# Dense sampling: the weighing of nine taps dealt out in three threes around the spreads

## The chip, the cores and the metric

The kernel runs on one core of one Trainium2 chip. The metric is the device time of one execution in microseconds (us). Five engines work beside each other, each in its own order, and meet at semaphores: TensorE (PE; its weight loads are shown apart as PEld), VectorE (DVE), ScalarE (ACT), GpSimd (POOL) and SyncE (SP), which here only issues transfers.

## The reference, cut to what matters

Four convolution blocks follow each other, each of the form `x = x + block(groupnorm(x))`, on x of 8 images, 32 channels, 128 by 128 pixels. The change is in the last one, a deformable convolution of nine taps: every tap t of every pixel reads the image at a place shifted by its own offsets (bilinear), the nine samples are weighed by a 32 by 32 matrix each, added up, and scaled by a mask:

```python
sampled = (1.0 - wy1f) * ((1.0 - wx1f) * g00 + wx1f * g01) + wy1f * ((1.0 - wx1f) * g10 + wx1f * g11)
sampled = sampled.reshape(B, C, K2, Ho * Wo)
wk = weight.reshape(O, C, K2)
out = jnp.einsum('bckp,ock->bop', sampled, wk).reshape(B, O, Ho, Wo)
out = out * mod.mean(axis=1, keepdims=True) + bias[None, :, None, None]
```

## The kernel before, in words

The eight images are worked in two groups of four (4 images by 32 channels fill the 128 partitions). Where the offsets are small, a group's last block is done by `Dense.run`: it goes over the 128 rows in 32 steps of four rows. Step u does three things at once, each engine in an order that is written out by hand:

- it prepares the coefficients ("hats") of rows u + 1. `spread_y` and `spread_x` (matmuls of line L2211, four to a call, two pairs) copy offsets over the partitions into PSUM; half 0 has taps 0 to 3, half 1 taps 4 to 7, `spread_last` the ninth tap and the mask. ACT keeps the y half in SBUF (`keep_y`, L2284), then DVE multiplies the x half onto it (`products`, L2332, one instruction for each pair).
- it samples rows u: six rounds of `sample` (matmuls of L2261), each emptied from PSUM by ACT (`copy_samples`, L2304).
- it weighs the samples of rows u - 1 with the nine matrices (`weigh`, matmuls of L2273, four matmuls a tap), and DVE scales the sum (`finish`: L2343 out of PSUM, then L2346 adds the residual). SP then stores the rows (L2397).

The y half and x half of a pair use the same PSUM banks, so the second y half must wait until DVE has read the first products out, pair by pair; and round 1 of `sample` takes the banks in which `weigh` has added up, so it must wait until `finish` has read them:

```python
# spread_y, i == 1:
pe.wait_ge(self.main_ready, 4 * u + pair + 1)    # counted up by L2332
# sample, i == 1:
pe.wait_ge(self.scale_done, u)                   # counted up by L2343
```

PE's order in a step is: `spread_y` half 0, `weigh` taps 0 to 2, `spread_x` half 0, `weigh` taps 3 to 8, `spread_y` half 1, `sample` 0 and 1, `spread_x` half 1, `sample` 2 and 3, `spread_last`, `sample` 4 and 5. DVE's order is: `turn_patches` (L2325), the two products of half 0, `finish` of rows u - 1, the two products of half 1, `clip_y` (L2312, 512 wide, SBUF to SBUF), `product_last` (L2337, counts up `hat_ready`, for which the next step's first `spread_y` waits), `clip_x` (L2312). POOL works on the patches (`stage`: L2184 and L2185, then L2191 and L2192; `keep_even`: L2199) and, once the store of rows u - 1 has landed, on the residual (`restore`, L2206), behind which L2184 and L2185 of the next patches stand. A fp32 matmul shows as two records in the trace: 24 records of L2273 are three taps, 48 are six, and 8 of L2211 are one call of a half.

Of the kernel before, what the change touches and what calls it, by code (L numbers as in the profile page):

```python
# [677 lines left out]
class TileConv:  # L678
# [14 lines left out]
    def run(self, pe, used, between):  # L693


        end = self.taps * self.units
        for at in range(end + self.LAG * (GI - 1)):
            for b in range(GI):
                if not 0 <= at - self.LAG * b < end:
                    continue  # L700
                u, t = divmod(at - self.LAG * b, self.taps)
                n = GI * u + b
                r = slice(C * b, C * b + C)
                dy, dx = divmod(t, 3)
                if t == 0 and n >= len(self.acc):
                    pe.wait_ge(used, n - len(self.acc) + 1)
                for q in range(4):
                    r0 = PAD + self.row_of(u, q) + dy - 1
                    ins = pe.matmul(self.bank(n)[C * q:C * q + C, :], self.w[r, t, :],  # L709
                                    self.xn[r, r0:r0 + 3 * self.row_step + 1:self.row_step, PAD + dx - 1:PAD + dx - 1 + W],  # L710
                                    start=(t == 0), stop=(t == self.taps - 1))
                if t == self.taps - 1:
                    ins.then_inc(self.conv_done, 1)
            between(at)
# [1160 lines left out]
K2 = 9  # L1875
# [218 lines left out]
K2 = 9  # L2094
# [8 lines left out]
class Dense:  # L2103
# [279 lines left out]
    def run(self):  # L2383


        with ExitStack() as ctx:  # L2386
            block = ctx.enter_context(self.nc.Block())

            @block.sync
            def _(sp):  # L2390
                for u in range(NB4):
                    if u + 2 < NB4:
                        sp.wait_ge(self.mod_spread, u + 1)
                        self.load(sp, u + 2)
                    if u >= 1:
                        sp.wait_ge(self.out_done, u)
                        sp.dma_start(self.out_v[:, 4 * u - 4:4 * u, :], self.xr[(u - 1) % 2][:, :, :]).then_inc(self.stored[(u - 1) % 2], 16)  # L2397
                sp.wait_ge(self.out_done, NB4)
                sp.dma_start(self.out_v[:, H - 4:H, :], self.xr[(NB4 - 1) % 2][:, :, :]).then_inc(self.stored[(NB4 - 1) % 2], 16)
                for slot in range(2):  # L2400
                    sp.wait_ge(self.stored[slot], 16 * (NB4 // 2))

            @block.gpsimd
            def _(pool):
                pool.memset(self.hat[1][:, :, :, W:PC], 0.0).then_inc(self.pads_cleared, 1)
                self.restore(pool, 0)
                for u in range(1, NB4):
                    if u + 1 < NB4:
                        self.stage(pool, u + 1)
                    self.keep_even(pool, u)  # L2410
                    self.restore(pool, u)

            @block.tensor
            def _(pe):
                for u in range(NB4):
                    more = u + 1 < NB4
                    if more:
                        self.spread_y(pe, u + 1, 0)
                    if u > 0:
                        self.weigh(pe, u - 1, range(0, 3))  # L2420
                    if more:
                        self.spread_x(pe, u + 1, 0)
                    if u > 0:
                        self.weigh(pe, u - 1, range(3, K2))
                    if more:
                        self.spread_y(pe, u + 1, 1)
                    self.sample(pe, u, 0)
                    self.sample(pe, u, 1)
                    if more:
                        self.spread_x(pe, u + 1, 1)  # L2430
                    self.sample(pe, u, 2)
                    self.sample(pe, u, 3)
                    if more:
                        self.spread_last(pe, u + 1)
                    self.sample(pe, u, 4)
                    self.sample(pe, u, 5)
                self.weigh(pe, NB4 - 1, range(K2))

            @block.scalar
            def _(act):  # L2440
                act.wait_ge(self.pads_cleared, 1)
                for u in range(NB4):
                    more = u + 1 < NB4
                    if more:
                        self.keep_y(act, u + 1, 0)
                        self.keep_odd(act, u + 1)
                        self.keep_y(act, u + 1, 1)
                    for i in range(4):
                        self.copy_samples(act, u, i)
                    if more:  # L2450
                        self.keep_last(act, u + 1)
                    for i in range(4, SG):
                        self.copy_samples(act, u, i)

            @block.vector
            def _(dve):
                for u in range(NB4):
                    more = u + 1 < NB4
                    if more:
                        self.turn_patches(dve, u + 1)  # L2460
                        self.products(dve, u + 1, 0)
                    if u > 0:
                        self.finish(dve, u - 1)
                    if more:
                        self.products(dve, u + 1, 1)
                    if u + 2 < NB4:
                        self.clip_y(dve, u + 2)
                    if more:
                        self.product_last(dve, u + 1)
                    if u + 2 < NB4:  # L2470
                        self.clip_x(dve, u + 2)
                self.finish(dve, NB4 - 1)
# [76 lines left out]
```

## Time and profile before

| what | us |
|---|---|
| median of three runs | 3009.36 (3006.67 to 3010.37) |
| the profiled execution | 3010.58 |
| its span, first to last instruction | 3008.7 |
| PE busy | 2446.1 (81%) |
| DVE busy | 1773.9 (59%) |
| ACT busy | 1529.5 (51%) |
| POOL busy | 1027.2 (34%) |

A busy share is a mean over all four blocks. The span is what the sums below are made against; the execution's own time lies 1.9 us above it.

### The profile page before, as it was taken

To read this page: it belongs to the slowest core of one execution; us is meant where nothing else is said; L and a number is where in the kernel's file an instruction comes from. 1 tells how busy PE (TensorE), PEld (TensorE's weight loads), DVE (VectorE), ACT (ScalarE), POOL (GpSimd) and SP (SyncE) were. 2 spreads that over 40 slices of the span, in tenths; PEclk is the share of its full clock that TensorE was granted. 3 is DMA by queue.
4 is the path that set the end of the run, shared out by engine and by line. 5 is a ranking of instruction groups with operands and counts; after the bars stand their busy time and mean duration, and the time that the engine had idled before them with its cause. 6 is when DMAs were issued, how large, how long until landed. Compare 5 with 4: busy or idle time off the path is not lost. (4 is left out here: it accounts for less than half of the span.)

```text
span 3008.7 us, 98681 instructions
## 1 busy us (share of the span) xinstructions
PE 2446.1 (81%) x44813; PEld 1582.0 (53%) x44813; DVE 1773.9 (59%) x2823; ACT 1529.5 (51%) x1757; POOL 1027.2 (34%) x740
## 2 busy tenths in 40 slices
PE   1675993739999839999999917599996589999998
PEld 1673442527777615455555515377774344555555
DVE  5895656335555475567667661455554745666764
ACT  1222554235555444567666642255555345667665
POOL 0331000035555310355555300455552204554552
PEclk7897996869999959799999958799998688999999
DMA  1677722011111122111221130111113121211221
GB/s 34 169 203 140 110 31 112 3 39 31 27 31 27 32 111 72 55 63 66 67 69 63 53 120 11 35 34 31 27 27 120 31 73 52 69 63 66 67 70 40
DMA packets 219789, 191.42 MB, mean 64 GB/s; under 512 B 77037, under 2 KB 170785, under 8 KB 218785
## 3 DMA queue, kind: packets, MB, share of 16 engines
q1 hardware_dynamic: 219360, 185.02, 22.3%
q8 instruction: 353, 5.78, 0.8%
q14 instruction: 76, 0.61, 0.1%
HBM read 119.96 MB, written 65.01 MB: 61 GB/s over the span
## 5 line engine op out<-in xcount | busy, mean ns | idle before, releaser
L2211 PE MATMUL dense_banks<-dense_arena,kept_spread_yx 32*128 32x512 f32 x2432 | 477.8, 665 | 16.7 <-ACT dense_arena L2284 5.0
L1499 ACT ACTIVATE snake_samp<-snake_s 128x1024 f32<-128x1024 f32 x320 | 321.0, 1023 | 301.6 <-PE snake_s L1429 301.5
L2332 DVE TENSOR_TENSOR dense_arena<-dense_banks,dense_arena 128x1024 f32<-128x1024 f32 x256 | 301.5, 1219 | 245.3 <-PE dense_banks L2211 245.3
L1562 DVE TENSOR_SCALAR snake_hat<-snake_spread 128x1024 f32<-128x1024 f32 x256 | 301.4, 1219 | 207.4 <-PE snake_spread L1407 207.4
L2284 ACT ACTIVATE dense_arena<-dense_banks 128x1024 f32<-128x1024 f32 x256 | 248.6, 1021 | 264.7 <-PE dense_banks L2211 260.2
L1429 PE MATMUL snake_s<-snake_hat,snake_xt 64*64 64x128 f32 x10240 | 338.0, 275 | 19.3 <-ACT snake_samp L1499 19.1
L2261 PEld LDWEIGHTS dense_banks<-dense_arena 64*64 64x64 f32 x11264 | 266.9, 133 | 145.3 <-ACT dense_arena L2304 94.4
L2304 ACT ACTIVATE dense_arena<-dense_banks 128x864 f32<-128x864 f32 (+1 forms) x384 | 299.2, 834 | 65.7 <-PE dense_banks L2261 65.5
L1429 PEld LDWEIGHTS snake_s<-snake_hat,snake_xt 64*64 64x64 f32 x10240 | 285.6, 134 | 85.6 <-issue 42.2
L2261 PE MATMUL dense_banks<-dense_arena 64*64 64x108 f32 x11264 | 307.8, 257 | 0.5
L2273 PE MATMUL dense_banks<-dense_arena,kept_w_dcn 64*64 64x264 f32 x4608 | 285.0, 388 | 3.6 <-ACT dense_arena L2304 3.6
L709 PE MATMUL dense_banks<-xn,kept_w_off 32*32 32x512 f32 x4608 | 184.8, 642 | 125.9 <-PEq L53 111.8
L2273 PEld LDWEIGHTS dense_banks<-dense_arena,kept_w_dcn 64*64 64x64 f32 x4608 | 164.2, 133 | 160.6 <-ACT dense_arena L2304 52.4
L1444 PE MATMUL snake_s<-snake_samp,kept_w_dsc 64*64 64x256 f32 x4096 | 247.5, 380 | 0.2
L2211 PEld LDWEIGHTS dense_banks<-dense_arena,kept_spread_yx 32*128 32x128 f32 x2432 | 161.5, 189 | 153.6 <-issue 75.0
L1407 PE MATMUL snake_spread<-snake_rw,kept_spread_y 32*128 32x256 f32 x2048 | 152.4, 413 | 94.3 <-DMA snake_rw<-steps 84.2
L709 PE MATMUL snakeoff_acc<-xn,kept_w_off 32*32 32x512 f32 x3072 | 119.8, 637 | 116.4 <-PEq L53 116.4
L709 PEld LDWEIGHTS dense_banks<-xn,kept_w_off 32*32 32x32 f32 x4608 | 109.9, 107 | 197.9 <-issue 153.2
L1367 POOL TENSOR_TENSOR snake_step<-xn 128x1240 f32<-128x1240 f32 (+1 forms) x64 | 176.2, 2753 | 104.3 <-DVE snake_xt L1554 94.8
L1375 POOL TENSOR_TENSOR snake_xt<-snake_xt,kept_of_pair 128x1280 f32<-128x1280 f32 x64 | 148.5, 2320 | 162.2 <-ACT snake_xt L1493 162.2
L1444 PEld LDWEIGHTS snake_s<-snake_samp,kept_w_dsc 64*64 64x64 f32 x4096 | 147.5, 133 | 70.5 <-issue 21.2
L843 PE MATMUL gateconv_acc<-gateconv_low,gateconv_w 128*64 128x512 f32 x384 | 175.3, 611 | 0.0
(326 smaller groups left out, 3565.2 us busy)
## 6 DMA issues: line engine op xcount, KB each, us to landing
dense_arena<-offs SPq DMA_DIRECT2D x576, 56.0 KB
x<-blur_x SPq DMA_DIRECT2D x16, 1024.0 KB, 5.1
pre<-snake_ob SPq DMA_DIRECT2D x32, 512.0 KB, 4.0
out<-dense_arena SPq DMA_DIRECT2D x64, 256.0 KB, 3.1
gateconv_low<-x SPq DMA_DIRECT2D x24, 512.0 KB, 9.5
dense_arena<-offs SPq DMA_DIRECT2D x256, 48.0 KB
offs<-dense_arena SPq DMA_DIRECT2D x64, 144.0 KB
residual0Silu_x<-x SPq DMA_DIRECT2D x16, 512.0 KB, 10.7
```

What stands on the lines that cost most here:

```text
L709: ins = pe.matmul(self.bank(n)[C * q:C * q + C, :], self.w[r, t, :], self.xn[r, r0:r0 + 3 * self.row_step + 1:self.row_step, PAD + dx - 1: ...
L1367: pool.tensor_tensor(step[:, :, 0:n].rearrange("p x q -> p q x"), xn[:, r0 + 1:r0 + 1 + n, c0:c0 + SU], xn[:, r0:r0 + n, c0:c0 + SU], ALU. ...
L1429: ins = pe.matmul(banks[64 * j:64 * j + 64, bp, m * P:(m + 1) * P], xt[u % 2][r, v, :, :].rearrange("p b c -> p (b c)"), strided(hat[u % 2 ...
L1444: ins = pe.matmul(banks[64 * bp:64 * bp + 64, to, 0:256], k.w_dsc[r, t, :], samp[u % 2][r, bp, m0:m0 + SW // 2, slot, :], start=False, sto ...
L1499: act.activation(samp[u % 2][:, :, i * MS:(i + 1) * MS, :, :].rearrange("p b m t h -> p b (m t h)"), sample_at(u, i)[:, :, :], ACT.Copy).t ...
L1562: ins = dve.tensor_scalar(strided(hat[u % 2][:, 0:1], GUARD + (4 * tau + 2 * half) * SW * SR, [[8, 2], [SW * SR, 2], [SR, SW], [1, 8]]), s ...
L2211: return pe.matmul(bank[:, :], self.k.spread_yx[r, kind, :], self.cp[u % 2][r, tile, :], start=True, stop=True)
L2261: ins = pe.matmul(strided(banks[64 * v:64 * v + 64, bp, 0:1], at * PW, [[2 * width, K2], [width, 2], [1, PW]]), self.xt[u % 2][r, 2 * n + ...
L2273: ins = pe.matmul(banks[64 * bp:64 * bp + 64, v, 0:2 * PC], self.k.w_dcn[r, t, r], self.samp[r, bp, SLOT[t], :, :].rearrange("p r x -> p ( ...
L2284: act.activation(self.hat[u % 2][:, t:t + 2, :, 0:W].rearrange("p t r x -> p (t r) x"), self.p_hat[pair][:, :, :].rearrange("p t (r x) -> ...
L2304: act.activation(self.samp[:, :, :, :, n0 * PW:(n0 + nn) * PW].rearrange("p b t r x -> p b (t r) x"), self.sample_at(u, i)[:, :, 0:nn * PN ...
L2332: dve.tensor_tensor(h, self.p_hat[pair][:, :, :].rearrange("p t (r x) -> p (t r) x", x=W), h, ALU.mult).then_inc(self.main_ready, 1)
```

## The change

Steps that weigh and also prepare the next rows (u from 1 to 30) issue the last six taps in two parts: taps 3 to 5 where all six stood, and taps 6 to 8 behind `spread_y` half 1, next to `sample` 0. The matmuls, their operands and every other engine's order are unchanged. In the last step, which prepares nothing, the two parts stand next to each other.

```diff
                     if more:
                         self.spread_x(pe, u + 1, 0)
                     if u > 0:
-                        self.weigh(pe, u - 1, range(3, K2))
+                        self.weigh(pe, u - 1, range(3, 6))
                     if more:
                         self.spread_y(pe, u + 1, 1)
+                    if u > 0:
+                        self.weigh(pe, u - 1, range(6, K2))
                     self.sample(pe, u, 0)
                     self.sample(pe, u, 1)
```

## Rows read from the trace of the kernel before

**Rows 1.** The page's chain that ended last: shares of the span by line.
```profile
PE dense_banks L2211 7%; PE dense_banks L2273 5%; PE dense_banks L2261 4%; DVE dense_arena L2332 0%; DVE dense_arena L2312 0%; ACT dense_arena L2304 0%; DVE dense_arena L2337 0%; DVE dense_arena L2343 0%; ACT dense_arena L2284 0%; DVE dense_arena L2346 0%; ACTq L2386 0%
```

**Rows 2.** Timeline, PE: first and thirtieth changed step of group one (start, us, what).
```profile
1253.37 1.57 PE L2273 MATMUL dense_banks<-dense_arena,kept_w_dcn 64*64 64x264 f32 x24
...
1711.56 1.57 PE L2273 MATMUL dense_banks<-dense_arena,kept_w_dcn 64*64 64x264 f32 x24
```

**Rows 3.** Timeline, PE matmuls: one step of group two.
```profile
2859.27 1.57 PE L2273 MATMUL dense_banks<-dense_arena,kept_w_dcn 64*64 64x264 f32 x24
2860.77 1.67 PE L2211 MATMUL dense_banks<-dense_arena,kept_spread_yx 32*128 32x512 f32 x8
2862.37 2.90 PE L2273 MATMUL dense_banks<-dense_arena,kept_w_dcn 64*64 64x264 f32 x48
2865.20 1.14 PE L2211 MATMUL dense_banks<-dense_arena,kept_spread_yx 32*128 32x512 f32 x8
2866.27 1.71 PE L2261 MATMUL dense_banks<-dense_arena 64*64 64x108 f32 x64
2867.91 1.58 PE L2211 MATMUL dense_banks<-dense_arena,kept_spread_yx 32*128 32x512 f32 x8
2869.42 1.71 PE L2261 MATMUL dense_banks<-dense_arena 64*64 64x108 f32 x64
...
2872.55 1.34 PE L2261 MATMUL dense_banks<-dense_arena 64*64 64x108 f32 x48
2873.82 1.14 PE L2211 MATMUL dense_banks<-dense_arena,kept_spread_yx 32*128 32x512 f32 x8
2874.95 0.45 PE L2273 MATMUL dense_banks<-dense_arena,kept_w_dcn 64*64 64x264 f32 x4
```

**Rows 4.** Timeline, PE weight loads of the same step (idle before, releaser).
```profile
2868.36 0.30 PEld L2211 LDWEIGHTS dense_banks<-dense_arena,kept_spread_yx 32*128 32x128 f32 x4 [0.15 <-ACT dense_arena L2284]
```

**Rows 5.** Timeline, DVE: the same step.
```profile
2861.95 2.35 DVE L2332 TENSOR_TENSOR dense_arena<-dense_banks,dense_arena 128x1024 f32<-128x1024 f32 x2 [1.29 <-PE dense_banks L2211]
2865.34 0.71 DVE L2343 TENSOR_TENSOR dense_arena<-dense_banks,dense_arena 128x528 f32<-128x528 f32 x1 [1.03 <-PE dense_banks L2273]
...
2869.09 2.36 DVE L2332 TENSOR_TENSOR dense_arena<-dense_banks,dense_arena 128x1024 f32<-128x1024 f32 x2 [2.31 <-PE dense_banks L2211]
```

**Rows 6.** Timeline, DVE and POOL: the y clip beside POOL in two other steps.
```profile
2950.20 2.32 DVE L2312 TENSOR_SCALAR dense_arena<-dense_arena,kept_clip 128x512 f32<-128x512 f32 x1
...
2949.22 0.77 POOL L2206 TENSOR_SCALAR dense_arena<-xn,kept_std,kept_shift 128x512 f32<-128x512 f32 x1 [4.42 <-DMA out<-dense_arena]
...
2950.31 1.92 POOL L2185 TENSOR_TENSOR dense_arena<-xn 128x816 f32<-128x816 f32 x1
...
2666.99 0.54 DVE L2312 TENSOR_SCALAR dense_arena<-dense_arena,kept_clip 128x512 f32<-128x512 f32 x1
...
2667.12 2.19 POOL L2185 TENSOR_TENSOR dense_arena<-xn 128x816 f32<-128x816 f32 x1
```

**Rows 7.** Timeline, the last step of group two: PE, PEld and DVE.
```profile
2985.73 4.24 PE L2273 MATMUL dense_banks<-dense_arena,kept_w_dcn 64*64 64x264 f32 x72 [1.06 <-ACT dense_arena L2304]
2989.78 4.42 PE L2261 MATMUL dense_banks<-dense_arena 64*64 64x108 f32 x140
...
2989.56 0.93 PEld L2261 LDWEIGHTS dense_banks<-dense_arena 64*64 64x64 f32 x32
2990.79 0.76 PEld L2261 LDWEIGHTS dense_banks<-dense_arena 64*64 64x64 f32 x32 [0.30 <-DVE dense_arena L2343]
...
2990.03 0.71 DVE L2343 TENSOR_TENSOR dense_arena<-dense_banks,dense_arena 128x528 f32<-128x528 f32 x1 [5.69 <-PE dense_banks L2273]
```

**Rows 8.** Timeline, ACT and SP: the step of Rows 3.
```profile
2866.37 1.94 ACT L2284 ACTIVATE dense_arena<-dense_banks 128x1024 f32<-128x1024 f32 x2 [3.76 <-PE dense_banks L2211]
...
2866.80 0.36 SPq L2397 DMA_DIRECT2D out<-dense_arena  x1
```

**Rows 9.** The store's line, L2397: issue to landing.
```profile
DMA to landing us min/median/max: 2.0/3.1/4.4
```

## The prediction, made before the change was run

> **What bounds the kernel now.** I read the chain that ended last first: the only PE lines with a share in it are the three of the dense loop, 16% together [rows 1], and all of them stand in one loop of 32 steps, run twice. What the change is worth must be read from one step of that loop. The steps are regular: 29 of them lie between the two rows of group one, (1711.56 - 1253.37) / 29 = 15.80 us each [rows 2], and the step that I work with takes 2874.95 - 2859.27 = 15.68 [rows 3]. All times below are counted from its first weighing, 2859.27.
>
> PE is never out of work for long, but it is not PE's own speed that sets the step. The timeline of PE shows a half spread that nothing holds at 1.07 us from its start to the next matmul (5.93 to 7.00), and others of the same eight records at 1.60 (1.50 to 3.10) and 1.51 (8.64 to 10.15) [rows 3]. The view of weight loads shows what the second of these is: the second pair's weights are loaded 0.45 late, released by ACT L2284, and the next matmul comes 1.06 behind that load (9.09 to 10.15) [rows 3, 4]. So a half costs 1.06 from the moment its second pair is released, whatever the first did. DVE is the other half of the loop: the products of half 0 run from 2.68 to 5.03, those of half 1 from 9.82 to 12.18, the latter starting 1.18 behind PE's start of the x half that feeds them [rows 3, 5]. Behind the second comes `spread_last`, and `sample` 4 starts at 13.28, 1.10 after DVE's end [rows 3, 5]. The reader is to see one closed ring here: x half 1 on PE, two products on DVE, the mask's spread, `sample` 4 and 5, y half 0, and the next weighing. Anything that delays the start of x half 1 delays the step by as much; anything that shortens x half 1 after its first pair has started gains nothing, since DVE takes the pairs one after the other.
>
> The 0.12 us by which the mean step is longer than the clean one is the y clip (L2312): it takes 0.54 when it starts before POOL's L2185, and 2.32 when L2185 runs, ending only behind it [rows 6].
>
> **The change, part by part.** No matmul is added or removed. Six taps took 2.83 (3.10 to 5.93), three take 1.50 when a spread follows [rows 3]; so 24 more records cost 1.33, and a change between weighing and spreading about 0.17. Where `sample` follows a weighing directly I have the last step: 72 records to the first sample in 2989.78 - 2985.73 = 4.05 [rows 7], against 1.50 + 2 x 1.33 = 4.16 with a spread behind, so this seam is 0.11 cheaper: the third part takes 1.39.
>
> *The seam itself.* In the last step the first weights of `sample` are loaded at 2989.56, under the weighing, which goes on to 2989.97 [rows 7]; the seam exposes no weight load, and I charge none. The Trainium skill, page "TensorE: Matmul & The Clock Gate", section "The mechanism", says otherwise: a weight load overlaps running matmuls only in another row group, and both kinds use the same two halves of the array. By it the load would start only at 2989.97, 0.41 later, and the sum would be up to 60 x 0.41 = 25 us more; the row shows the load running under the matmuls, and the row decides.
>
> *The first wait: y half 1.* With three taps in front of it instead of six, it starts at 3.10 + 1.50 = 4.60. Its first pair is free, but the second product of half 0 ends at 5.03. A release takes 0.05 from DVE to PE (L2343 ends at 2990.74, the load it frees starts at 2990.79 [rows 7]). So the second pair is released at 5.08, and the third part of the weighing starts at 5.08 + 1.06 = 6.14. First sample: 6.14 + 1.39 = 7.53, instead of 7.00. That is 0.53 late. Six taps covered this wait; three don't. Bounds: 0.42 (the seam at 1.33 and a release 0.05 sooner) to 0.60.
>
> *The second wait: `sample` 1.* It needs L2343, which needs the last tap. Before, L2343 started at 6.07 and ended at 6.78 [rows 5], behind a y half and before `sample` 1 was due at about 7.8. Now weighing and sampling stand next to each other, as in the last step: there the load for round 1 starts 1.01 behind the first sample matmul, 0.30 of it idle, released by L2343 [rows 7]. So round 1 starts at 7.53 + 1.01 = 8.54. Rounds of 64 and 48 records take 1.64 and 1.27 [rows 3], so one of 32 takes 0.90: x half 1 starts at 9.44 instead of 8.64, 0.80 late. Queued behind the waiting round on PE is just that x half, and DVE waits for it. Bounds on this second part: 0.15 to 0.32 (0.27 in the sum).
>
> *What is given back.* y half 1 is 1.33 earlier at its first pair, so ACT L2284, which began 1.17 behind it and takes 1.94 for both [rows 3, 8], would end at 7.71, before x half 1 wants it: the hold of 0.45 on x half 1 goes. As said, this gains nothing: the products start 1.18 behind its first pair, at 10.62, and take 2.36, to 12.98 instead of 12.18. `sample` 2 and 3 end at 9.44 + 1.07 + 1.64 = 12.15, and `spread_last` then stands until 12.98 + 0.05 for the second product. `sample` 4 at 14.08 (before 13.28); 1.27 and 1.13 behind it the next step, at 16.48 [rows 3]. The step is 0.80 longer.
>
> *DVE, ACT, SP and POOL.* `finish` starts at 7.78 (L2343 stands 0.25 behind the first sample matmul in [rows 7]) instead of 6.07; the store went 1.46 behind it, at 7.53 [rows 5, 8], and goes at 9.24, so `finish` is clear of the products at 10.62. ACT ends the y half at 7.71, before the first samples are there. POOL's L2206 waits for its landing, and L2185 starts 1.09 behind L2206 [rows 6]. With a landing of 2.0, 3.1 or 4.4 [rows 9], L2185 starts at 12.3, 13.4 or 14.7, and the y clip asks at 12.9. So the median landing lets the clip through, and a landing under some 2.5 does not. Bounds: all clips free, -0.12 per step; all held like the worst of [rows 6], 12.9 + 2.32 = 15.2, and L2337 (as wide as L2343, so some 0.7) behind it to 15.9, where the next y half wants it at 14.08 + 1.27 = 15.35: +0.5. I take -0.05, nearer the median landing.
>
> *Sum.* Steps 1 to 30 of two groups: 60 x (0.80 - 0.05) = 45 us. Against the profiled execution, 3010.58 + 45 = 3055.6; that execution lies 1.2 above the median of the runs shown, so I give **3055 us**, 1.5% slower. By the parts' own bounds, 60 x (0.57 - 0.12) to 60 x (0.92 + 0.5) is +27 to +85.
>
> **The rivals.**
> - *The hold on x half 1 pays for the new one* (12%). ACT's 0.45 goes, and if the ring ran through PE alone, the step would be 0.80 - 0.44 = 0.36 longer: +22, 3031 us. For it: that hold is in the weight loads [rows 4]. Against it: DVE starts at the first pair and takes 2.36.
> - *The clip is caught* (8%). The store would no longer stand right behind the loads on SP, so it may land faster; if nearly every landing falls just under 2.5, the clip is held in most steps, 60 x (0.80 + 0.5) = 78, 3087 us. The Trainium skill, page "SBUF — State Buffer", section "Who interferes with whom", has the rule for it: whichever of the two starts first keeps the shared port for its whole instruction. By that rule the rows of the clip agree, 0.54 and 2.32.
> - *The later finish frees the clip and nothing else happens* (3%): faster. L2346 is later, so L2185 no longer stands in front of the y clip, -0.12 x 60 = -7 us, 3002 us. It decides only where both new waits together cost under 0.12; that needs DVE's products 0.43 earlier and `sample` 1 not waiting, against the 0.30 of [rows 7].
> - *Nothing moves* (5%): other slack in the ring takes up both waits, 3009 us. Against it: the ring shows none between x half 1 and the next step.
>
> **How the numbers follow.** My forecast has 72%. A measurement of this kernel can tell about 0.2%, 6 us, from no change. Forecast and the first two rivals are slower: 0.92; same 0.05; faster 0.03. The range reaches down to the first rival, 3031, and up to 3076, short of the caught clip: it leaves out half of the first rival, the second and the last two, with a tail of the forecast, about 2 in 10.
>
> **What would show it.** PE's timeline of a step: 24, 8, 24, 8 and 24 records in front of the 64 of `sample`; y half 1 at about 1.54 instead of 1.07, its second pair released by DVE L2332; `sample` 0 and 1 at some 1.9 instead of 1.64, a weight load in it released by L2343; x half 1 back at 1.07; `spread_last` longer, waiting for L2332; a step of about 16.4. Wrong I am if y half 1 stays at 1.07, if `sample` 1 doesn't wait, if the spread behind `sample` 3 swallows the delay, or if L2312 is held in most steps.

## The result, and the profile after

The changed kernel takes 3051.77 us in the median (3050.18 to 3052.43) against 3006.67 for the kernel before in the same session, a ratio of 1.0148 with a 95% interval of 1.0134 to 1.0161: 1.5% slower, as predicted (3055, range 3031 to 3076). The span of the profiled execution went from 3008.7 to 3050.0.

The chain that ended last is still the dense loop's, but two lines of DVE now have a share that can be seen in it, L2343 and L2332 with 1% each (before: 0% each, [rows 1]):

```profile
PE dense_banks L2211 7%; PE dense_banks L2273 5%; PE dense_banks L2261 4%; DVE dense_arena L2343 1%; DVE dense_arena L2332 1%; DVE dense_arena L2312 0%; DVE dense_arena L2337 0%; ACT dense_arena L2304 0%; ACT dense_arena L2284 0%; DVE dense_arena L2346 0%; ACTq L2386 0%
```

The timeline of PE, first and thirtieth changed step of group one, answers to [rows 2]:

```profile
1250.76 1.57 PE L2273 MATMUL dense_banks<-dense_arena,kept_w_dcn 64*64 64x264 f32 x24
...
1730.22 1.57 PE L2273 MATMUL dense_banks<-dense_arena,kept_w_dcn 64*64 64x264 f32 x24
```

(1730.22 - 1250.76) / 29 = 16.53 us a step, where it was 15.80. In group two it is 16.54 (first and thirtieth changed step at 2530.50 and 3010.03) instead of 15.76 (2513.12 and 2970.05). So the changed steps take 30 x 0.73 + 30 x 0.78 = 45 us more, the 45 of the prediction's sum. The spans differ by 41 only, because work that was not changed took 4 less in this profile; the first changed step already begins 2.6 earlier.

One step on PE, answering to [rows 3]:

```profile
2860.76 1.57 PE L2273 MATMUL dense_banks<-dense_arena,kept_w_dcn 64*64 64x264 f32 x24
2862.25 1.67 PE L2211 MATMUL dense_banks<-dense_arena,kept_spread_yx 32*128 32x512 f32 x8
2863.85 1.56 PE L2273 MATMUL dense_banks<-dense_arena,kept_w_dcn 64*64 64x264 f32 x24
2865.34 1.62 PE L2211 MATMUL dense_banks<-dense_arena,kept_spread_yx 32*128 32x512 f32 x8
2866.90 1.56 PE L2273 MATMUL dense_banks<-dense_arena,kept_w_dcn 64*64 64x264 f32 x24
2868.28 1.98 PE L2261 MATMUL dense_banks<-dense_arena 64*64 64x108 f32 x64
2870.19 1.14 PE L2211 MATMUL dense_banks<-dense_arena,kept_spread_yx 32*128 32x512 f32 x8
2871.26 1.71 PE L2261 MATMUL dense_banks<-dense_arena 64*64 64x108 f32 x64
2872.91 2.00 PE L2211 MATMUL dense_banks<-dense_arena,kept_spread_yx 32*128 32x512 f32 x6
2874.83 1.34 PE L2261 MATMUL dense_banks<-dense_arena 64*64 64x108 f32 x48
2876.10 1.14 PE L2211 MATMUL dense_banks<-dense_arena,kept_spread_yx 32*128 32x512 f32 x8
2877.23 0.45 PE L2273 MATMUL dense_banks<-dense_arena,kept_w_dcn 64*64 64x264 f32 x4
```

For `spread_last`, one row of the step before that [rows 3] leaves out:

```profile
2871.06 1.55 PE L2211 MATMUL dense_banks<-dense_arena,kept_spread_yx 32*128 32x512 f32 x6
```

Read the distances between the starts. y half 1 holds PE for 2866.90 - 2865.34 = 1.56 instead of 1.07; `sample` 0 and 1 for 1.91 instead of 1.64; x half 1 for 1.07 instead of 1.51; `spread_last` for 1.92 instead of 1.48 (2871.06 to 2872.55, both rounded). The step is 16.47. So the 0.44 that x half 1 no longer waits is waited again, to the hundredth, in `spread_last`. The weight loads of the step name who released each load that is newly late, in order L2332, L2343 and L2332; at x half 1, where ACT released it before [rows 4], none is late:

```profile
2865.84 0.30 PEld L2211 LDWEIGHTS dense_banks<-dense_arena,kept_spread_yx 32*128 32x128 f32 x4 [0.20 <-DVE dense_arena L2332]
...
2868.06 0.93 PEld L2261 LDWEIGHTS dense_banks<-dense_arena 64*64 64x64 f32 x32
2869.29 0.76 PEld L2261 LDWEIGHTS dense_banks<-dense_arena 64*64 64x64 f32 x32 [0.30 <-DVE dense_arena L2343]
2870.19 0.31 PEld L2211 LDWEIGHTS dense_banks<-dense_arena,kept_spread_yx 32*128 32x128 f32 x8
...
2873.78 0.29 PEld L2211 LDWEIGHTS dense_banks<-dense_arena,kept_spread_yx 32*128 32x128 f32 x2 [0.57 <-DVE dense_arena L2332]
```

On DVE, beside [rows 5], the products of half 1 have kept their 1.18 behind the start of x half 1 (2871.37 against 2870.19) and their length, and so end 12.96 into the step instead of 12.18:

```profile
2863.43 2.36 DVE L2332 TENSOR_TENSOR dense_arena<-dense_banks,dense_arena 128x1024 f32<-128x1024 f32 x2 [0.28 <-PE dense_banks L2211]
2868.53 0.71 DVE L2343 TENSOR_TENSOR dense_arena<-dense_banks,dense_arena 128x528 f32<-128x528 f32 x1 [2.75 <-PE dense_banks L2273]
...
2871.37 2.35 DVE L2332 TENSOR_TENSOR dense_arena<-dense_banks,dense_arena 128x1024 f32<-128x1024 f32 x2 [1.40 <-PE dense_banks L2211]
```

One row moved that the sum had taken over from before: the store's line, where [rows 9] had a median of 3.1.

```profile
DMA to landing us min/median/max: 2.0/2.3/3.9
```

### The profile page after: what moved, and what is told of

It is laid out like the page before. It is cut to its first block and busy times, and to the rows that moved or that the text cites. A ratio compares the mean times of both kernels' runs of the same rounds, so it can differ in the third digit from the quotient of the medians.

```text
span 3050.0 us, 98681 instructions
## 1 busy us (share of the span) xinstructions
PE 2483.9 (81%) x44813; PEld 1586.3 (52%) x44813; DVE 1783.6 (58%) x2823; ACT 1549.4 (51%) x1757; POOL 1028.0 (34%) x740
## 5 line engine op out<-in xcount | busy, mean ns | idle before, releaser
L2211 PE MATMUL dense_banks<-dense_arena,kept_spread_yx 32*128 32x512 f32 x2432 | 505.6, 664 | 15.0 <-ACT dense_arena L2284 5.0
L2332 DVE TENSOR_TENSOR dense_arena<-dense_banks,dense_arena 128x1024 f32<-128x1024 f32 x256 | 301.6, 1220 | 190.2 <-PE dense_banks L2211 190.2
L2261 PEld LDWEIGHTS dense_banks<-dense_arena 64*64 64x64 f32 x11264 | 274.4, 133 | 126.0 <-issue 50.0
L2261 PE MATMUL dense_banks<-dense_arena 64*64 64x108 f32 x11264 | 318.8, 257 | 6.0
L2273 PE MATMUL dense_banks<-dense_arena,kept_w_dcn 64*64 64x264 f32 x4608 | 298.8, 391 | 3.6 <-ACT dense_arena L2304 3.6
L2312 DVE TENSOR_SCALAR dense_arena<-dense_arena,kept_clip 128x512 f32<-128x512 f32 (+1 forms) x192 | 181.6, 974 | 0.0
```

The source lines that it names most:

```text
L2211: return pe.matmul(bank[:, :], self.k.spread_yx[r, kind, :], self.cp[u % 2][r, tile, :], start=True, stop=True)
L2261: ins = pe.matmul(strided(banks[64 * v:64 * v + 64, bp, 0:1], at * PW, [[2 * width, K2], [width, 2], [1, PW]]), self.xt[u % 2][r, 2 * n + ...
L2273: ins = pe.matmul(banks[64 * bp:64 * bp + 64, v, 0:2 * PC], self.k.w_dcn[r, t, r], self.samp[r, bp, SLOT[t], :, :].rearrange("p r x -> p ( ...
L2312: ins = dve.tensor_scalar(x, x, self.k.clip[:, kind, 0:1], self.k.clip[:, kind, 1:2], ALU.max, ALU.min)
L2332: dve.tensor_tensor(h, self.p_hat[pair][:, :, :].rearrange("p t (r x) -> p (t r) x", x=W), h, ALU.mult).then_inc(self.main_ready, 1)
```

## The experiments

The theory is that of the prediction: two new waits, y half 1 for the second product of half 0 (0.53 with the seam) and `sample` 1 for L2343 (0.27), both passed on whole by a ring that runs through DVE. Against it stand three others: that a third part of the weighing costs PE something by itself; that the hold which vanished on x half 1 pays part of it back; and that the later `finish`, with POOL's L2185 in front of the y clip, is what costs. Each experiment has the order of the tap ranges around x half 0 and y half 1 as its name: the change is 3-3-3, the kernel before 3-6-0. The code cuts of 3-5-1 and 3-0-6 are against the change, those of 6-3-0 and 4-5-0 against the kernel before.

**5 taps of cover, 1 behind (3-5-1).**

```diff
-                        self.weigh(pe, u - 1, range(3, 6))
+                        self.weigh(pe, u - 1, range(3, 8))
...
-                        self.weigh(pe, u - 1, range(6, K2))
+                        self.weigh(pe, u - 1, range(8, K2))
```

> Three taps ahead of x half 0, five behind it, one behind y half 1: same number of parts and the same seam between weighing and sampling as in the change, but five taps of cover for DVE's products. Two waits (mine): y half 1 starts at 3.10 + 2.39 = 5.49 of a step, after the release at 5.08, so the first wait is gone (y half 1 back at 1.07 us); the second stays (sample 0 and 1 at 1.91). The step is 16.01 us, 0.33 over the clean step of before; with the clip as in the change +17 to +20 us against before, some 25 less than the change. Rival, the third part itself costs (changes between kinds of matmul on PE): as many parts as in the change, so +45 us again. Rival, the later finish and POOL behind it: L2346 ends as far ahead of the products of half 1 as in the change (3.76 us), so +45 us again.

Measured: 3023.51 against 3006.15, ratio 1.0054 (1.0040 to 1.0068), +17.4 us. PE in one step, and the weight load for `sample` 1 in it:

```profile
1347.10 1.57 PE L2273 MATMUL dense_banks<-dense_arena,kept_w_dcn 64*64 64x264 f32 x24
...
1350.19 2.46 PE L2273 MATMUL dense_banks<-dense_arena,kept_w_dcn 64*64 64x264 f32 x40
1352.58 1.14 PE L2211 MATMUL dense_banks<-dense_arena,kept_spread_yx 32*128 32x512 f32 x8
1353.65 0.68 PE L2273 MATMUL dense_banks<-dense_arena,kept_w_dcn 64*64 64x264 f32 x8
1354.14 1.98 PE L2261 MATMUL dense_banks<-dense_arena 64*64 64x108 f32 x64
1356.06 1.14 PE L2211 MATMUL dense_banks<-dense_arena,kept_spread_yx 32*128 32x512 f32 x8
...
1355.15 0.76 PEld L2261 LDWEIGHTS dense_banks<-dense_arena 64*64 64x64 f32 x32 [0.30 <-DVE dense_arena L2343]
```

y half 1 is back at 1.07, `sample` 0 and 1 stay at 1.92: one wait gone, the other left, and the time is that of the wait that is left. There are three parts as in the change, and `finish` stands equally close in front of the products of half 1, but it takes 28 us less (two sessions): neither of those two makes these 28. What a third part costs by itself is small: the first sample comes 7.04 into the step (1354.14 - 1347.10), against 7.00 with two parts.

**The first wait alone (6-3-0).**

```diff
-                        self.weigh(pe, u - 1, range(0, 3))
+                        self.weigh(pe, u - 1, range(0, 6))
...
-                        self.weigh(pe, u - 1, range(3, K2))
+                        self.weigh(pe, u - 1, range(6, K2))
```

> Six taps ahead of x half 0, three behind it, none behind y half 1: two parts as before, only three taps of cover for the products of half 0, and y half 1 again between weighing and sampling. Two waits (mine): x half 0 starts at 2.83, is not held (1.07), its products end at 2.83 + 1.18 + 2.36 = 6.37; y half 1 starts at 5.40 and its second pair waits to 6.42 (y half 1 at about 2.08); the first sample comes at 7.48 instead of 7.00; sample 1 doesn't wait (1.64). Step 16.16, +0.48; +24 to +29 us against before. Rival, the third part costs: no third part, so no more than before, or up to 0.53 less per step since x half 0 is no longer held (-32 us). Rival, the later finish: L2346 is earlier against the products than in before (5.7 us ahead instead of 4.7), so no loss.

Measured: 3035.28 against 3006.15, ratio 1.0094 (1.0078 to 1.0109), +29.1 us. PE in one step:

```profile
1383.38 1.14 PE L2211 MATMUL dense_banks<-dense_arena,kept_spread_yx 32*128 32x512 f32 x8
1384.45 1.56 PE L2273 MATMUL dense_banks<-dense_arena,kept_w_dcn 64*64 64x264 f32 x24
1385.95 2.15 PE L2211 MATMUL dense_banks<-dense_arena,kept_spread_yx 32*128 32x512 f32 x8
1388.02 1.71 PE L2261 MATMUL dense_banks<-dense_arena 64*64 64x108 f32 x64
1389.66 1.14 PE L2211 MATMUL dense_banks<-dense_arena,kept_spread_yx 32*128 32x512 f32 x8
```

x half 0 is no longer held (1.07 instead of 1.60), and still y half 1 stands for 2.07 with only three taps in front of it. Two parts, an early `finish`, no wait at `sample` 1 (1.64), and a slower kernel: losing the cover of y half 1 costs by itself.

**One tap moved ahead of x half 0 (4-5-0).**

```diff
-                        self.weigh(pe, u - 1, range(0, 3))
+                        self.weigh(pe, u - 1, range(0, 4))
...
-                        self.weigh(pe, u - 1, range(3, K2))
+                        self.weigh(pe, u - 1, range(4, K2))
```

> Four taps ahead of x half 0, five behind it, none behind y half 1. Two waits (mine): x half 0 starts at 1.94, its second pair is still released by ACT at 2.04, so it ends at 3.10 as before; five taps end at 5.49, the second product of half 0 releases y half 1 at 3.12 + 2.36 + 0.05 = 5.53, so a hold of 0.04 only; first sample at 6.59 instead of 7.00, and everything behind it 0.41 earlier: step 15.27, -25 us against before (2982). Rival, the ring holds slack that takes small shifts up, or PE's parts cost by their number: two parts as before, 3007 as before. Rival, finish and POOL: L2346 lies as far ahead of the products as before (4.7), so 3007.

Measured: 2984.28 against 3006.15, ratio 0.9925 (0.9911 to 0.9939), 21.9 us faster. The same balance run the other way: in the kernel before, y half 1 started 0.85 us later than DVE had released it; one tap moved ahead of x half 0, into the time in which x half 0 stood waiting for ACT, takes some of that back. PE in one step:

```profile
1343.71 2.01 PE L2273 MATMUL dense_banks<-dense_arena,kept_w_dcn 64*64 64x264 f32 x32
1345.65 1.22 PE L2211 MATMUL dense_banks<-dense_arena,kept_spread_yx 32*128 32x512 f32 x8
1346.80 2.46 PE L2273 MATMUL dense_banks<-dense_arena,kept_w_dcn 64*64 64x264 f32 x40
1349.19 1.17 PE L2211 MATMUL dense_banks<-dense_arena,kept_spread_yx 32*128 32x512 f32 x8
1350.29 1.71 PE L2261 MATMUL dense_banks<-dense_arena 64*64 64x108 f32 x64
```

x half 0 at 1.15 and y half 1 at 1.10: both holds nearly nothing. The first sample comes 6.58 into the step; 6.59 was expected.

**The clip behind `product_last`, in the change.**

```diff
-                    if u + 2 < NB4:
-                        self.clip_y(dve, u + 2)
                     if more:
                         self.product_last(dve, u + 1)
                     if u + 2 < NB4:
+                        self.clip_y(dve, u + 2)
                         self.clip_x(dve, u + 2)
```

> The change, with the y clip behind product_last in DVE's order, so that a clip held by POOL's L2185 no longer delays hat_ready. Two waits (mine): the clip is worth 0.05 us a step in the change, so 3 us less than the change (3049, +42 against before), hardly to be told; every step at 16.48. Rival, the later finish and POOL's L2185 in front of the clip are what costs: the loss goes, 3007 to 3012.

Measured: 3060.11 against 3006.15, ratio 1.0182 (1.0167 to 1.0196), 8 us more than the change (two sessions). My expectation was wrong. PEld, DVE and POOL at the end of one step:

```profile
1400.92 0.31 PEld L2211 LDWEIGHTS dense_banks<-dense_arena,kept_spread_yx 32*128 32x128 f32 x8 [1.29 <-DVE dense_arena L2312]
...
1398.99 3.06 DVE L2312 TENSOR_SCALAR dense_arena<-dense_arena,kept_clip 128x512 f32<-128x512 f32 x3
...
1398.66 1.93 POOL L2185 TENSOR_TENSOR dense_arena<-xn 128x816 f32<-128x816 f32 x1
```

The next y half 0 waits for `hat_ready` and also for the clip (`y_clipped`), which I had left out; asking only behind L2337, the clip meets L2185 in steps in which it would have slipped ahead, and PE waits for the clip itself. The experiment doesn't tell the theories apart, since it moved the cost it meant to remove.

**All six behind y half 1 (3-0-6).**

```diff
-                    if u > 0:
-                        self.weigh(pe, u - 1, range(3, 6))
...
-                        self.weigh(pe, u - 1, range(6, K2))
+                        self.weigh(pe, u - 1, range(3, K2))
```

> Three taps ahead of x half 0, none behind it, all six behind y half 1: the first wait made four times as long, with no more parts than before. Two waits (mine): y half 1 starts at 3.10 right behind x half 0 and its second pair waits for the release at 5.08 (y half 1 at about 3.05 instead of 1.07); six taps to 8.86; sample 1 waits as in the change (1.91); x half 1 at 10.77 instead of 8.64. Step 17.81, +2.13, +125 us against before (3131). Rival, a hold on x half 1 that pays part of it back (0.45 a step): +100. Rival, the number of parts costs: two parts as before, 3006.

Measured: 3180.15 against 3007.57, ratio 1.0569 (1.0553 to 1.0585), +172.6 us, 48 more than the waits explain. The timeline has two kinds of step. Of the 58 between the first and the thirtieth step of the two groups, 31 take 17.81 to 18.18, 24 of them the expected 17.81; the other 27 take 19.5 in the mean, and 27 x 1.7 = 46 is the excess. What differs is the weighing behind the hold; windows over it, in two steps that follow each other (us; busy time and count of PE, PEld, DVE, ACT, POOL; granted clock; DMA):

```profile
2882.00:2885.40 3.40, 3.40 (x38) 2.12 (x40) 0.00 (x0) 1.02 (x1) 0.69 (x1) 0.54 0.20 69
...
2901.40:2904.20 2.80, 2.80 (x51) 1.89 (x53) 0.00 (x0) 1.11 (x2) 1.17 (x1) 1.00 0.24 86
```

and its rows on PE:

```profile
2881.98 4.59 PE L2273 MATMUL dense_banks<-dense_arena,kept_w_dcn 64*64 64x264 f32 x48
...
2901.47 2.90 PE L2273 MATMUL dense_banks<-dense_arena,kept_w_dcn 64*64 64x264 f32 x48
```

In the first the granted clock was 0.54, near the lower of its two levels (1.2 and 2.4 GHz), in the second 1.00. So the waits are of the size that they should be, and in this deal there is a second price on PE, the clock. In the change itself the dense loop's clock stayed at 1.00.

**The clip right behind `finish`: before, the change and 4-5-0.** With the y loads on a semaphore of their own, so that it waits for these four alone, the clip can run while POOL is waiting for the store:

```diff
-                         ).then_inc(self.loaded[u % 2], 16)
+                         ).then_inc(self.loaded_y[u % 2], 16)
...
                     if u > 0:
                         self.finish(dve, u - 1)
+                    if u + 2 < NB4:
+                        self.clip_y(dve, u + 2)
                     if more:
                         self.products(dve, u + 1, 1)
-                    if u + 2 < NB4:
-                        self.clip_y(dve, u + 2)
```

> The kernel before with the same move of the y clip and nothing else: what the held clip was worth there. Every step at 15.67 instead of 15.78 in the mean: 6 us less than before (3000). If the later finish of the change gave back what my working says, no more than these 6 us can be had from the clip.

> The change with the same move of the y clip: the mean step of the change is 16.535 and the clean one 16.48, so 3 us less than the change (3048, +42 against before). The loss of the change stays whole without any clip near POOL's L2185. Rival, POOL in front of the clip makes the loss: it goes, 3000 to 3010.

> Four taps ahead of x half 0 and five behind it, and the y clip moved in DVE's order from behind the products of half 1 to right behind finish, with a semaphore of its own for the four y loads. In deal_450 the clean step is 15.27 and the mean 15.39; the difference is the clip held by POOL's L2185. Right behind finish (about 7.1 of a step) POOL stands waiting for the store, so no clip is held and every step is 15.27: 7 us less than deal_450, 2977, 30 less than before. Rival: the clip runs into something else there (a y load not landed, POOL's L2199) and delays the products of half 1, which have 2.3 us in front of them: no gain over deal_450 or a loss.

Measured, against 3007.57: before with this clip 3002.93, ratio 0.9985 (0.9976 to 0.9994); the change with it 3049.57, 1.0137 (1.0122 to 1.0153); 4-5-0 with it 2977.52, 0.9903 (0.9888 to 0.9918). In the profiles of all three every step takes the clean length, 15.67, 16.47 and 15.26. DVE and POOL in a step of the last (its lines stand one further down: L2313 is the clip, L2207 and L2186 were L2206 and L2185):

```profile
2670.63 0.53 DVE L2313 TENSOR_SCALAR dense_arena<-dense_arena,kept_clip 128x512 f32<-128x512 f32 x1
...
2673.88 0.77 POOL L2207 TENSOR_SCALAR dense_arena<-xn,kept_std,kept_shift 128x512 f32<-128x512 f32 x1 [3.71 <-DMA out<-dense_arena]
...
2674.96 1.91 POOL L2186 TENSOR_TENSOR dense_arena<-xn 128x816 f32<-128x816 f32 x1
```

The change costs 46.6 us with the clip out of POOL's way, 0.80 in each of 60 steps or 48: the loss is not the clip's. The 4-5-0 deal with this clip beats both kernels: by 30 us the one before, and by 74 the change (3051.77 - 2977.52, two sessions).

## Why the prediction was right

- *The seam.* The third part took 2868.28 - 2866.90 = 1.38 (predicted 1.39), and the first weights of `sample` are loaded at 2868.06, under the last matmuls of the weighing (to 2868.46), as in [rows 7]. What the Trainium skill says in "TensorE: Matmul & The Clock Gate", section "The mechanism", that a load overlaps only in another row group, does not hold for this seam: the first four loads for `sample` start between 2868.06 and 2868.08, together with the last four matmul records of the weighing, and by the code some of them are for the rows that the weighing's last matmul uses (64 to 127). The measurement decides. The same section of the Trainium skill makes an exception for a load into the background weight buffer; no run shows whether this is one.
- *The first wait.* The second pair of y half 1 was released 5.08 into the step, and the third part started at 6.14, both as worked out. Shown by 6-3-0, where it stands alone, and by 3-5-1, where it is gone.
- *The second wait.* The load for `sample` 1 started 1.01 behind the first sample matmul, 0.30 of it idle. Shown by 3-5-1, where it stands alone.
- *Nothing given back.* Shown by the profile after: 1.51 to 1.07 at x half 1, 1.48 to 1.92 at `spread_last`. The rival that the hold on x half 1 pays is out.
- *The ring.* The step of 16.47 was forecast as 16.48. The four other deals had sums of 16.01, 16.16, 15.27 and 17.81 on record before they ran, and their shortest steps are 16.00, 16.15, 15.26 and 17.81. That leaves little room for another account.
- *The clip.* The forecast was 0.05 less per step. Over both groups the mean step lay 0.11 above the clean one before (15.78 against 15.67) and lies 0.06 above it now (16.53 against 16.47), so the size was right. That is luck, for its reason was not. I took the median landing of before, 3.1, to let the clip through. The landing fell to 2.3, as the rival of the caught clip had it, and the clip took over 1 us in 36 of the 60 steps, where it was 37 before. So one of the prediction's signs of being wrong, L2312 held in most steps, was met; it could tell nothing, since the kernel before met it too. But L2185, starting sooner, also ended sooner: in the step below (DVE, POOL, PE) the clip ends at 1364.81 and L2337 at 1365.42. The next y half 0 starts at 1365.56, 1.33 behind `sample` 4 instead of 1.27, and the weighing behind it still at 1366.63, 16.47 behind the weighing of the step before. The hold is there and hidden.

```profile
1363.04 1.77 DVE L2312 TENSOR_SCALAR dense_arena<-dense_arena,kept_clip 128x512 f32<-128x512 f32 x1
1364.74 0.68 DVE L2337 TENSOR_TENSOR dense_arena<-dense_banks,dense_arena 128x512 f32<-128x512 f32 x1
...
1362.62 1.91 POOL L2185 TENSOR_TENSOR dense_arena<-xn 128x816 f32<-128x816 f32 x1
...
1365.56 1.14 PE L2211 MATMUL dense_banks<-dense_arena,kept_spread_yx 32*128 32x512 f32 x8
1366.63 0.68 PE L2273 MATMUL dense_banks<-dense_arena,kept_w_dcn 64*64 64x264 f32 x8
```

Why the store lands sooner was not tried; that it no longer stands right behind the loads on SP's queue fits, and is only argued.

- *The reading of [rows 6].* The prediction has the clip at 0.54 when it starts before L2185 and at 2.32 when L2185 runs, and takes them, at its second rival, as agreeing with the rule that it cites there. By the rows, the clip starts ahead of L2185 in both steps, at 2666.99 against 2667.12 and at 2950.20 against 2950.31, each time while POOL's L2184 was running:

```profile
2949.94 0.41 POOL L2184 COPY dense_arena<-xn 128x272 f32<-128x272 f32 x1
...
2666.75 0.41 POOL L2184 COPY dense_arena<-xn 128x272 f32<-128x272 f32 x1
```

A lead of 0.13 was enough and one of 0.11 was not, so who starts first does not decide by itself; when the port was taken, these rows don't show. The sum uses only the two lengths and stands without this reading. The last step of the sum is rounded up, from 3055.6 - 1.2 = 3054.4 to 3055, which changes nothing.

## What to carry to other kernels

Work that stands between a producer's start and its consumer on an in-order engine is cover, and it is worth what the producer on the other engine still needs: count both before moving it (here six taps, 2.83 us, covered 2.36 of DVE; three did not, five did). When a wait vanishes from one place, follow the ring to the next place that waits for the same engine before counting it as a gain. And if less cover is too little, try a shift the other way: the deal with one tap moved ahead of x half 0 (4-5-0) was the faster kernel.

## What the runs showed of the hardware

- Behind equal holds PE's clock fell in some steps and not in others: in 3-0-6 the six taps behind y half 1 took 4.4 at a granted clock of 0.54 in one step and 2.7 at 1.00 in the next, though x half 0 and y half 1 had taken 4.64 in front of either. It fell in 27 of 58 steps, never in two that follow each other; why in these and not in the others stays open.
- A clip that asks while POOL is in one of several instructions in a row can get in at the seam before L2185, but only with a lead. In the 336 steps of six kernels (the one before, the change, 3-5-1, 6-3-0, 4-5-0 and 3-0-6), every clip that started 0.13 or more ahead of L2185 took 0.98 at most; every one that started less than 0.12 ahead, or behind its start, ended 0.28 to 0.29 behind L2185, after up to 2.32.
- Two matmuls of 32 rows take as long as four beside each other: a half spread costs 1.06 from the moment its second pair is released (2865.84 to 2866.90 in the change), and 1.07 where both pairs start together (2870.19 to 2871.26).
